# Padding rows in quarters, joined units of maxima and a new issue order in an attention and mixture-of-experts kernel

### What does this kernel compute?

```python
q = rope(x @ wq_w.T + wq_b)              # 16 heads of 16
k, v = rope(x @ wk_w.T + wk_b), x @ wv_w.T + wv_b   # 4 heads, each repeated for 4 query heads
att = softmax(where(tril, q @ k.T / 4, -inf))
x = layernorm(x + (att @ v) @ cp_w.T + cp_b)
weights, indices = top_k(sigmoid(gate_w @ x) + gate_b, 4)
h3 = silu((x @ w1_routed) * (x @ w3_routed))        # for each expert
routed = sum over the 4 of weight * (h3 @ w2_routed)
x = layernorm(x + shared(x) + routed)
```

### What does the change do?

The padding DMA is taken from the fourth load of queries and split into four, each issued by SyncE right behind the DMA of the maxima of head groups 8, 9, 10 and 11. In the second half of a sequence, row tiles have one unit over the first 512 keys for each head, and one over the rest (128 to 512 keys); the units over the rest are joined over four heads where it is 128 wide, and over two where it is 256, in one bank with one reduction. `ORDER` is another list; it has 312 `a` where the old one has 352. Behind the last `a` come 45 `x` in the old list and 42 in the new.

```diff
+PADDED = (8, 9, 10, 11)
+assert NE == 4 * len(PADDED)
 ...
     if q:
-        return [(i, (h,), c, HALF, c0) for i in range(TH, TT) for h in range(G) for c0, c in ((0, HALF), (HALF, (i + 1) * P - HALF))]
+        units = []
+        for i in range(TH, TT):
+            rest = (i + 1) * P - HALF
+            per = HALF // rest
+            units += [(i, (h,), HALF, HALF, 0) for h in range(G)]
+            units += [(i, tuple(range(h, h + per)), rest, rest, HALF) for h in range(0, G, per)]
+        return units
 ...
 ORDER = """
 ...
-xrwvvaaswxaxeaxaacxrxaswxaaarsvvaxarcxaaxxcaasxaaxxwrarxaxarcavvaxxxrxaxaaxcxarvmxaxcararrxaacaxvcaxaxraxacxaassxxavrvae
-xaxxcraarxaxvxccxxvxawxxaaxcaxaxsaaxxaxvxrxxnxmvxxccxvxcxxvxxxnxxxcvxxveocxxxvccxxxvxxxccvxcxcnxxxcxvxxxcvxxxxxxxxvccvve
-rnc
 ...
+axxrvaxarcaxarxaaxaxxaxaxrvcxcaxaarcxccxarxcvmvxxaxaaxaxvxxcaxaxcaxxvxxaxaxrxxvvcccxwexaaawcxxvxxxvxaxaxccccaxaxaxaxaaxx
+asvxacxaxxvxxmcvxxcxvxxnxcxxcxvxxxxxvxnexxrxcvcxxxvxcxxvcxxxcvxxxvxxxonxxxxxvcvvsen
 """
 ...
                         xload(1, 0)
                         xload(1, 1)
-                    if s == 3:
-                        sp.wait_ge(s_const, CONSTS)
-                        sp.dma_start(xs_dram[NE * REG:NE * REG + NE * P, :].rearrange("(m p) c -> p m c", p=P),
-                                     padrow[:, :].unsqueeze(1).to_broadcast([P, NE, ROW])).then_inc(s_pad, 16)
 ...
                     sp.dma_start(QS[ROWS:QROWS, QAT[(k // 2) % NSLOT], g % 2 * G:(g % 2 + 1) * G, :]
                                  .rearrange("s h (i t) -> s (h i) t", t=P), MT[:, :]).then_inc(s_mrow, 16)
+                    if k in PADDED:
+
+                        m0 = NE * REG // P + 4 * PADDED.index(k)
+                        sp.wait_ge(s_const, CONSTS)
+                        sp.dma_start(xs_dram[m0 * P:(m0 + 4) * P, :].rearrange("(m p) c -> p m c", p=P),
+                                     padrow[:, :].unsqueeze(1).to_broadcast([P, 4, ROW])).then_inc(s_pad, 16)
 ...
-                    sp.wait_ge(s_pad, 16 * NX)
+                    sp.wait_ge(s_pad, 16 * (NE + len(PADDED)))
```

More of the change, by code:

```diff
@@ L145 @@
 ORDER = """
[L146 to L152, removed]
-xrwvvaaswxaxeaxaacxrxaswxaaarsvvaxarcxaaxxcaasxaaxxwrarxaxarcavvaxxxrxaxaaxcxarvmxaxcararrxaacaxvcaxaxraxacxaassxxavrvae
-xaxxcraarxaxvxccxxvxawxxaaxcaxaxsaaxxaxvxrxxnxmvxxccxvxcxxvxxxnxxxcvxxveocxxxvccxxxvxxxccvxcxcnxxxcxvxxxcvxxxxxxxxvccvve
-rnc
+aaaaaapdlapappdpldppaaaaaaaaaadaaaaalamapaaplapadxxxaaaxpxxxavxlaxaaxaxxavmaxaadaxdxpxaaxxaxvmvxaxaxaxaxaaexaxxpxvvxaxaa
+xxawxaxvvmaexaxaaxxaxaxpxxaxvxaxaaxlalxvxaaxxaxaaxavvxaaxxnxaxaxeadxxpaawvsmdvvwxaaaxxpaxxnxxaxvaxxaaxaaexpxxadaasxvvasx
+axaaaxaxpxxaxavaxaaaxxdpaxaxxavmvvxxaxnxaxxaaxnxxxaadxvwvwwxxwaaarxaaexaxxavvraxaaxxaaaxaxxrxaxxaaxxasrvvaxaaaxxxrxxaswl
+axxamvvxaaxxaxaaxxxavrvraxxeaaxaxaxararxaraaxvsvsaoxrrxrxwlaaxxaxarxaxsxvvaraoxnaxxaxamvxraxaxaxxaxaaxxxavvmvreaxawxaxax
+axlaxraxaxwxraxaxxvmvsvxaxwxaxnxaaxxorxaxnxcsaxxvvxaxaxacxxvoxxxlaaxxvvemxaaxxwnxaxaxcaxacraracxxaxvvasxxaxaaxxxawxaxvvm
+axaaxcaxcawxwxerxaxaoxvvaxxxanxxxaxvvxaaxracaexlawxcxrrxawxcsacaxaxvvxxxaaaxaxxrrxxvvxxraaaxxrrexaraaxxsxavmvaxrnxxraxar
+axwaravcssrveaxcaaxrxcawxaxnnrxxxvcvsxcxxaaaxrccrxaxasxaraxvvxaxaxrxwxaaxaxcrxrxsxxaamvrvxaaxaxxarsrarsxarvvaxeaxxrcrara
+axxrvaxarcaxarxaaxaxxaxaxrvcxcaxaarcxccxarxcvmvxxaxaaxaxvxxcaxaxcaxxvxxaxaxrxxvvcccxwexaaawcxxvxxxvxaxaxccccaxaxaxaxaaxx
+asvxacxaxxvxxmcvxxcxvxxnxcxxcxvxxxxxvxnexxrxcvcxxxvxcxxvcxxxcvxxxvxxxonxxxxxvcvvsen
 """
```

### Where does the old version spend its time?

One profiled execution on the slowest core, in us unless ns is written; L12 is line 12 of the kernel. 1 busy time (PEld: TensorE's weight loads), 2 busy tenths in 40 slices (PEclk: granted clock), 3 DMA queues, 4 the chain that ended last, 5 costly groups with the idle time before them and its releaser, 6 DMA issues.

```text
span 547.7 us, 12228 instructions
## 1 busy us (share of the span) xinstructions
PE 514.0 (94%) x3775; PEld 362.8 (66%) x3775; DVE 439.8 (80%) x1142; ACT 373.3 (68%) x845; POOL 291.7 (53%) x340
## 2 busy tenths in 40 slices
PE   8789969999999999999899898899999999999985
PEld 5555525445464555454422387799999999999874
DVE  3589958999999999999893178987787887877675
ACT  2537746788988787878879366467667676767434
POOL 5322422377220766659878755577654544445292
PEclk9989979999999999999999799999999999999999
DMA  5563631022541711641212451477544343331595
GB/s 150 86 156 69 133 118 59 2 78 78 96 69 44 159 49 60 151 133 47 88 43 96 125 172 36 139 248 227 167 128 148 107 124 110 112 123 44 173 409 187
DMA packets 53134, 64.96 MB, mean 119 GB/s; under 512 B 8091, under 2 KB 46638, under 8 KB 53072
## 3 DMA queue, kind: packets, MB, share of 16 engines
q1 hardware_dynamic: 45024, 45.60, 30.7%
q0 software_dynamic: 7344, 18.38, 10.1%
q10 hardware_dynamic: 704, 0.20, 0.2%
HBM read 32.49 MB, written 25.62 MB: 106 GB/s over the span
## 4 chain that ended last, share of the span: by engine, by line
PE 61%; DVE 15%; POOL 11%; issue 5%; DMA 4%; ACT 2%; SPq 0%; POOLq 0%; DVEq 0%; ACTq 0%
PE psH L1811 13%; PE psS L1608 8%; PE psO L1593 8%; PE psT L1578 7%; DVE MX L1256 6%; POOL xs_scratch L820 4%; PE psX L1779 3%; PE psG L1822 3%; PE psS L1675 2%; PE psS L1613 2%; PE psY L1839 2%; PE psY L1836 2%; PE psY L1835 2%; PE psY L1838 2%; PE psY L1837 2%
## 5 line engine op out<-in xcount | busy, mean ns | idle before, releaser
L1256 DVE TENSOR_REDUCE MX<-psS 128x1 f32<-128x512 f32 (+3 forms) x344 | 182.2, 596 | 13.6 <-PE psS L1613 8.3
L944 ACT ACTIVATE prob<-psT 128x512 f32<-128x512 f32 (+3 forms) x384 | 164.9, 497 | 39.4 <-PE psT L1578 37.7
L1608 PE MATMUL psS<-KS,QS 96*128 96x512 bf16 (+3 forms) x384 | 110.8, 332 | 4.5 <-DMA QS<-qp 2.3
L1578 PE MATMUL psT<-QS,KS 98*128 98x512 bf16 (+3 forms) x384 | 108.5, 331 | 4.9 <-DMA QS<-MT 4.6
L897 POOL DMA_INDIRECT y_scratch<-ys,dst x79 | 76.9, 973 | 65.7 <-ACT ys L1106 50.7
L853 POOL TENSOR_SCALAR_AFFINE_SELECT prob<-prob 128x512 f32<-128x512 f32 x64 | 41.6, 651 | 77.7 <-ACT prob L944 77.3
L1593 PE MATMUL psO<-prob,V 128*32 128x512 f32 (+3 forms) x768 | 78.0, 507 | 5.2 <-POOL prob L853 5.1
L820 POOL DMA_INDIRECT xs_scratch<-x1row,slotu x64 | 65.5, 1023 | 30.5 <-issue 15.1
L1811 PE MATMUL psH<-wU,xh 128*128 (+1 forms) x380 | 80.8, 334 | 0.5 <-DVE z L1415 0.4
L1578 PEld LDWEIGHTS psT<-QS,KS 98*128 98x128 bf16 x384 | 34.6, 98 | 50.2 <-ACT prob L944 22.1
L1608 PEld LDWEIGHTS psS<-KS,QS 96*128 96x128 bf16 x384 | 37.5, 99 | 39.1 <-DVE MX L1256 21.4
(11 more groups left out here) (278 smaller groups left out, 1013.2 us busy)
## 6 DMA issues: line engine op xcount, KB each, us to landing
xs<-xs_scratch SPq DMA_DIRECT2D x80, 134.0 KB
y<-y_scratch SPq DMA_DIRECT2D x16, 512.0 KB, 10.6
wU_raw<-in_L_ffn_w_routed_dram SPq DMA_DIRECT2D x32, 176.0 KB, 4.0
QS<-qp SPq DMA_DIRECT2D x42, 128.0 KB, 4.1
xs_scratch<-padrow SPq DMA_DIRECT2D x1, 2144.0 KB
xs_scratch<-padrow SPq DMA_DIRECT2D x16, 134.0 KB
x1row<-in_L_attn_x_dram SPq DMA_DIRECT2D x4, 512.0 KB, 6.4
out_dram<-x1row SPq DMA_DIRECT2D x7, 256.0 KB, 3.7
```

The lines of the kernel that those rows point to most:

```text
L944: nc.scalar.activation(prob[:, step % NPROB, h, 0:HALF - c0], ps[:, 0:HALF - c0], ACT.Exp).then_inc(s_Tfree, 1)
L1256: found = nc.vector.tensor_reduce(out=MX[:, c0 // HALF, heads[0]:heads[-1] + 1, i - TH * q], in_=src, op=ALU.max, axis=AX_X)
L1578: mm(ps[:, 0:HALF - c0], KS[b][:, g, j * P:(j + 1) * P], QS[:, QAT[(k // 2) % NSLOT], g % 2 * G + h, c0:HALF], start=True, stop=True).then ...
L1608: last = mm(ps[:, e * dist:e * dist + cols], QS[0:ROWS, QAT[(k // 2) % NSLOT], g % 2 * G + h, (i - TH * q) * P:(i - TH * q + 1) * P], KS[b ...
```

### How fast was the old version?

| | before |
|---|---|
| median of 3 runs | 547.17 us (544.12 to 548.14) |
| profiled execution: time, span | 549.45 us, 547.7 us |
| busy in the span: PE, DVE, ACT, GpSimd | 514.0, 439.8, 373.3, 291.7 us |
| busy between 80 and 280 us: PE, DVE | 196.0, 188.1 us of 200 |
| padding at `NE * REG` | 1 DMA, 2,144 KB |
| rows of maxima (`QS<-MT`) | 16 DMAs, 8 KB each |

### What was expected?

The prediction took attention to have little slack, with PE busy 196.0 us and DVE 188.1 of 200. Its terms summed as 547.2 - 5.5 - 3 - 1 = about 537.7 us, range 531 to 545.

### Faster or slower?

The kernel now needs 2.5% less time.

The changed kernel takes 533.45 us (median of 4 runs, 532.57 to 535.17), the kernel before beside it 547.65 us: a ratio of 0.9754, with a 95% interval of 0.9709 to 0.9799. The profiled execution has a span of 532.5 us, where the one before had 547.7.

A forecast was written before the change was run, and what follows sets the result against it.

The forecast's parts named there:

- the padding: Attention, 70 to 74 us: 2,144 KB stands in the way of 8 KB; stall and half clock removed, 5.5 us back.
- joined maxima: Attention: fewer, wider reductions relieve DVE of 5.9 us; with PE nearly as full, 3 us counted.
- the new order: Closing stretch of attention: 42 score steps behind the last maxima where 45 were, clock averaging 0.91; 1 us counted.
- The way to a slower kernel: Second batch: quarters collide with query loads and scatters, stalling PE two or three times, clock dropping; about 550 us; slower 0.06.

### Why was the forecast right in its direction, and which terms were off?

The forecast was 537.7 us (531 to 545), from three terms: 5.5 us for the padding, 3 us for joined maxima, 1 us for the new order. The changed kernel took 533.45 us, within the range and 4 us below the forecast; but two of its terms were mis-sized: joining, counted at 3 us, gave nothing in the old order, and the order, counted at 1 us, gave about 5. That these two errors nearly offset each other in the sum is luck.

**The main cause.** The kernel gained 14.2 us (547.65 to 533.45) because two pauses of PE and the half clock behind each (0.50, the lower of its two levels) are gone. In the first, the 8 KB of row maxima landed behind 2,144 KB of padding, and PE stood still for 4 us from 70 to 74 us and then ran four more at a granted clock of 0.50. In the second, near the end of attention, a diagonal mask stood behind eight scatters on GpSimd's queue; PE idled 2.4 us and then ran at half clock (2.41 us, and 0.50 from 304 to 310 us). The stretch from the last row of maxima to the first expert matmul shrank from 30.9 to 24.5 us. Between the start and the last row of maxima the change won 7.4 us, of which 2.6 lie ahead of the first row and can't be put down to it. With both pauses taken away in the old order, and nothing joined, the kernel came 11.7 us below the one before (ratio 0.980, where the changed kernel has 0.975; the intervals overlap).

**The padding: right for the old order.** The forecast read a stall of 4 us and about 2 us of half clock, and counted 5.5 us. Moved alone, in the old order, the padding's quarters gave 7.1 us (538.56 against 545.63), 6.8 of them between the fourth and the sixth row of maxima. The Trainium skill's page "DMA: Bandwidth & Descriptors", in "Queues, rings and completion order", says that on each DMA engine the descriptors of a queue are consumed in ring order. The trace agrees: the 8 KB transfer, issued at 65.87 us on the queue of the 2,144 KB, was awaited by the next matmuls until 74.01.

**But the quarters were only one way to win it.** In the new order the single transfer of 2,144 KB, put back at its old place, took 534.04 us, a ratio of 0.977 beside 0.975: there the next row of maxima is issued 11.7 us after it and not 1.8, and PE doesn't stop at that place. The forecast added padding and order as separate gains; each of them removes the first pause by itself, and together they remove it once.

**Joining: the term that failed.** The forecast took 5.9 us of reductions off DVE, which was busy 188 of 200 us, and counted 3 us, since PE was nearly as full; PE, at 196 us, was in fact the fuller one. In the old order, joining the units gave nothing (539.11 us, against 538.56 without it). A high busy share didn't make DVE's reductions what PE waits for: the waits of the matmuls of maxima for banks that DVE empties summed to 20.8 us with joining and 21.4 without. In the new order as it stands joining is needed: with the units taken apart, side by side, that order took 544.96 us, hardly less than the kernel before (545.63) and 10.9 us more than with joined units. Nor was it chiefly DVE's time: when joined banks were kept but reduced head by head, the first expert matmul came only 1.6 us later and the median was 4.5 us higher (537.92), and with separate units 9.9 us later. Separate units take up to four banks where a joined one takes one, and PE's waits for a bank, on weight loads and matmuls, summed to 34.8 us (27.2 + 7.6), against 21.0 (18.2 + 2.8) in the changed kernel and 23.6 with joined banks reduced head by head. That the number of banks makes this difference is likely but not shown, as the separate units also stand in another sequence. The Trainium skill's "Perfetto Trace Analysis", in "Optimizing Scalar/DVE Operations", says that each operation has an overhead of its own, and that grouping into larger ones can improve throughput where the engine is saturated. The rows agree on the overhead: a reduction over 128 columns took 281 ns and one over 256 took 416, so by an estimate that lets each column cost the same, 146 ns (2 x 281 - 416) of each do not depend on the columns. On the kernel's time, with DVE busy 188 of 200 us, the grouping was worth nothing in the old order.

**The order: counted at 1 us, worth about 5.** With joined units in both, the new order took 534.04 us (with the single padding transfer) and the old one 539.11 (with the quarters) on the same chip. The forecast had the row that pointed there, a clock of 0.91 in the closing stretch, and took it for a general slackness behind the last maxima; it did not ask which wait had lowered it. It was the mask behind the scatters. Moving three scatters behind the last mask, in the old order and with nothing else of the new one, cut the stretch from 31.2 to 26.1 us and kept the clock at 1.00; the time was 11.7 us below the kernel before on its chip, and 7.1 with the padding alone (intervals that overlap; the trace decides). Moving six took the mask's wait away as well, but held up the last layer norms: PE idled 3.77 us there and only 4.5 us were gained (541.99 us). The new order has fewer scatters left at that point, 10 behind the last row of maxima where the old one has 16, and its mask waits 0.53 us for ACT and for no scatter. It isn't free of waits: near 223 us PE idles for a bank while DVE computes the expert weights of the routing ahead of a reduction, 1.67 us in the longest wait, and the clock averages 0.66 from 225 to 230 us. The kernel with the padding alone moved has no such pause between 200 and 240 us. What it costs was not measured.

**The way to a slower kernel did not come.** It was that the quarters stall PE in the second sequence. A quarter is followed by the next row of maxima after 7.6 us at the least, and PE has no wait for such a row in the whole trace. The pause near 223 us isn't theirs: with the single transfer put back it is there too (PE busy 37.6 us of the 40 from 200 to 240, clock 0.96).

**Open.** The last 1.4 us lie behind the first expert matmul (232.1 to 230.7 us); with the padding alone that part took 230.8 us already, and no run tells why the profile of the kernel before had more. What an order searched for separate units would take was not tried.

### What carries over to other kernels?

Where PE idles for some microseconds in the midst of matmuls, look at the granted clock behind it: here a wait of 2.4 us, once it was gone, left its stretch 5.1 us shorter. Look then at what stands ahead of the awaited instruction on its queue; here a big transfer and a run of scatters were harmless until something small and urgent was issued right behind them. And a busy share near full doesn't tell that work taken off an engine returns as time: do the part alone, and in each of the orders, before its gain is added to others.

### What did the runs show of the hardware?

The same 2,144 KB transfer next to running matmuls took nothing from PE that these runs resolve: with a DMA share of 1.12 and 265 GB/s, PE was busy 6.00 of 6.00 us, and the kernel took 534.04 us, where the one with the quarters took 533.45. A scatter of 128 rows holds GpSimd's queue for 1.28 us from start to start, 0.97 of them in the instruction and 0.30 between it and the next, so eight, by an estimate (8 x 1.28), can hold back a mask of 0.65 us by some 10 us; in the old order with the padding alone moved it started 2.7 us late. At a granted clock of 0.50, 24 matmuls over 384 columns took 2.79 us, and 1.57 us at 1.00.
